# Conditional per-batch products: token tiles in pairs, on the four quarters of the TensorE array

### Which function is being tuned?

```python
# x (64, 64, 1024) f32: 64 batches, 64 channels, 1024 features
W = cond_weights[itok]                     # one of 16 matrices 64x64 per batch
y = einsum('bct,bcd->bdt', x, W)           # 4096 rows ("tokens") of 1024 features
logits = y @ W_gate + b_gate               # 8 experts
_, top_idx = top_k(logits, 2)
y_all = relu(einsum('bsd,edh->bseh', y, W_e) + b_e)
return x + take_along_axis(y_all, top_idx[..., None], axis=2).mean(axis=2)
```

### What does the change do?

A pair of token tiles is multiplied in one go, at the even tile. Each of the four batches of the pair has its 64x64 matrix in one quarter of the array (64 rows by 64 columns), so no zero blocks are multiplied; `bd` becomes `wc`, which holds just the 64 columns for each partition. Both `psO` buffers are filled by one pair, and the pair waits until both were copied out. In the odd tile the two batches come out in exchanged halves of the partitions; the number of the output row is mended with two integer operations (`to_out`).

```diff
-        bd = raw[:, 2, 0:G * P].rearrange("p (g c) -> p g c", g=G)
+        wc = raw[:, 2, 0:G * C].rearrange("p (g c) -> p g c", g=G)
...
                 def product(n):
-                    s = n % G
-                    pe.wait_ge(s_xin[s], n // G * 16 + 16)
-                    pe.wait_ge(s_bd, (n + 1) * PAIR)
-                    if n >= 2:
-                        pe.wait_ge(s_yc, n - 1)
+                    for t in range(2):
+                        pe.wait_ge(s_xin[(n + t) % G], n // G * 16 + 16)
+                    pe.wait_ge(s_bd, (n + 2) * PAIR)
+                    if n:
+                        pe.wait_ge(s_yc, n)
                     for h in range(D // BANK):
-                        last = nc.tensor.matmul(psO[n % 2][:, h * BANK:(h + 1) * BANK], bd[:, s, :],
-                                                rows[:, s, h * BANK:(h + 1) * BANK], start=True, stop=True)
-                    last.then_inc(s_y, 1)
+                        for t in range(2):
+                            s = (n + t) % G
+                            for i in range(PAIR):
+                                at = slice(i * C, (i + 1) * C)
+                                to = C * ((i + t) % 2)
+                                last = nc.tensor.matmul(
+                                    psO[t][to:to + C, h * BANK:(h + 1) * BANK], wc[at, s, :],
+                                    rows[at, s, h * BANK:(h + 1) * BANK], start=True, stop=True,
+                                    tile_position=(i * C, to), skip_group_check=True)
+                            if h == D // BANK - 1:
+                                last.then_inc(s_y, 1)
...
                 for n in range(NTILE):
-                    product(n)
+                    if n % 2 == 0:
+                        product(n)
...
-                        nc.scalar.copy(bd[at, s, C * i:C * (i + 1)],
+                        nc.scalar.copy(wc[at, s, :],
                                        cw[at, bass.ds(c, 1), :].rearrange("p o c -> p (o c)")).then_inc(s_bd, 1)
...
-                V.memset(bd, 0.0).then_inc(s_bd0, 1)
...
                 def to_out(to, src, empty):
+                    own(V.tensor_scalar(empty, src, 1, P // 2, ALU.logical_shift_right, ALU.bitwise_and))
+                    own(V.scalar_tensor_tensor(src, empty, P // 2, src, ALU.bitwise_xor, ALU.bitwise_xor))
                     own(V.tensor_scalar(empty, src, float(P), float(TOK + P), ALU.is_lt, ALU.mult))
```

More of the change, by code:

```diff
@@ L110, in build @@
         first_to = sb("first_to", [P, EARLY], U32)
-        behind = sb("behind", [P, EARLY])
+        behind = sb("behind", [P, EARLY], U32)
         part_q = sb("part_q", [P, 1])
@@ L644, in _ @@
                 act.wait_ge(s_cw, 16 * (PAIR + 1))
-                act.wait_ge(s_bd0, 2)
                 regs = [act.alloc_register(f"cond{i}") for i in range(G * PAIR)]
@@ L964, in first_out @@
                 def first_out(lo, hi):
-                    to_out(first_to[:, lo:hi], first_f[:, lo:hi], behind[:, lo:hi])
+                    to_out(first_to[:, lo:hi], first[:, lo:hi], behind[:, lo:hi])
                     dve.sem_inc(s_to, 1)
@@ L1022, in _ @@
                     at = slice(q * R, (q + 1) * R)
-                    own(V.tensor_copy(ys[at, 1, 0:COLS], ys[at, 0, q * COLS:(q + 1) * COLS].bitcast(U32)))
-                to_out(idx_row[:, :], ys[:, 1, 0:COLS], ys[:, 1, COLS:2 * COLS])
+                    own(V.tensor_copy(ys[at, 1, 0:COLS].bitcast(U32), ys[at, 0, q * COLS:(q + 1) * COLS].bitcast(U32)))
+                to_out(idx_row[:, :], ys[:, 1, 0:COLS].bitcast(U32), ys[:, 1, COLS:2 * COLS].bitcast(U32))
                 dve.sem_inc(s_idx, 1)
```

### What does the profiler show before the change?

The page is one execution under the profiler, slowest core; times in us unless marked ns, Lnnn a source line. Parts: engine busy times, 40 slices in busy tenths (PEclk is TensorE's granted clock), DMA queues, the critical chain, the costliest instruction groups (busy, mean ns, idle before and its releaser), DMA issues.

```text
span 937.7 us, 16403 instructions
## 1 busy us (share of the span) xinstructions
PE 869.2 (93%) x4102; PEld 681.5 (73%) x4103; DVE 409.4 (44%) x537; ACT 256.8 (27%) x309; POOL 515.2 (55%) x560
## 2 busy tenths in 40 slices
PE   5977677999699999999999999999999999999993
PEld 3434335788587888888888888888888888888882
DVE  3746544554465336433553355333633554333320
ACT  4534320111353115112431133213311332111220
POOL 2163455673747675765475546655576467555411
PEclk9988778999899999999999999999999999999997
DMA  9987799746798557654675458544955554544422
GB/s 326 412 329 237 251 336 323 256 140 183 176 307 225 106 124 225 165 114 104 153 222 110 97 130 244 119 89 100 275 112 108 135 143 111 104 98 91 89 46 45
DMA packets 54472, 163.23 MB, mean 174 GB/s; under 512 B 14378, under 2 KB 14986, under 8 KB 54442
## 3 DMA queue, kind: packets, MB, share of 16 engines
q0 software_dynamic: 26720, 77.79, 38.2%
q1 hardware_dynamic: 21306, 67.65, 20.9%
q10 hardware_dynamic: 6416, 17.44, 4.7%
HBM read 106.47 MB, written 70.94 MB: 189 GB/s over the span
## 4 chain that ended last, share of the span: by engine, by line
PE 77%; issue 6%; DMA 5%; DVE 4%; another core or an unknown queue 3%; POOL 2%; ACT 1%; ACTq 0%; POOLq 0%; DVEq 0%; SPq 0%
PE psO L573 72%; PE psO L509 2%; POOL rows L416 2%; PE psG L521 1%; DMA out<-rows,first_to 1%; DMA wgc<-wgc 1%; DVE turned L814 1%; DMA rows<-y_rows,idx_g 1%; DMA y_rows<-ys 1%; ACT ys L664 1%; DMA out<-ys,first_to 1%; POOL out L430 0%; DMA raw<-in_L_cond_weights 0%; POOL idx_g L412 0%
## 5 line engine op out<-in xcount | busy, mean ns | idle before, releaser
L573 PE MATMUL psO<-w_hi,a_hi 128*128 (+1 forms) x1104 | 342.9, 392 | 11.2 <-DVE a_lo L962 9.2
L573 PE MATMUL psO<-w_hi,a_lo 128*128 (+1 forms) x1104 | 340.7, 390 | 1.5 <-issue 1.5
L573 PE MATMUL psO<-w_lo,a_hi 128*128 (+1 forms) x1104 | 340.9, 390 | 0.0
L416 POOL DMA_INDIRECT rows<-y_rows,idx_g x248 | 258.2, 1041 | 108.0 <-issue 55.4
L573 PEld LDWEIGHTS psO<-w_hi,a_hi 128*128 128x128 f32 x1104 | 207.0, 188 | 56.2 <-issue 13.5
L573 PEld LDWEIGHTS psO<-w_hi,a_lo 128*128 128x128 f32 x1104 | 207.8, 188 | 44.7 <-issue 1.5
L573 PEld LDWEIGHTS psO<-w_lo,a_hi 128*128 128x128 f32 x1104 | 207.8, 188 | 43.8 <-issue 0.5
L962 DVE TENSOR_TENSOR a_lo<-ys,a_hi 128x1024 fp32r<-128x1024 f32 x62 | 75.9, 1224 | 113.4 <-ACT a_hi L700 73.6
L688 ACT ACTIVATE ys<-ys 128x1024 f32<-128x1024 f32 x33 | 35.0, 1062 | 261.2 <-DVE ys L924 252.3
L688 ACT ACTIVATE rows<-rows 128x1024 f32<-128x1024 f32 x33 | 35.0, 1062 | 251.1 <-DVE rows L924 220.7
L924 DVE TENSOR_TENSOR rows<-psO,bias 128x1024 f32<-128x1024 f32 x33 | 40.3, 1222 | 127.9 <-PE psO L573 86.9
(11 more groups left out here) (126 smaller groups left out, 342.5 us busy)
## 6 DMA issues: line engine op xcount, KB each, us to landing
raw<-in_L_ffn_W_e SPq DMA_DIRECT2D x56, 512.0 KB
rows<-in_x SPq DMA_DIRECT2D x32, 512.0 KB
y_rows<-ys ACTq DMA_DIRECT2D x32, 512.0 KB
out<-in_x SPq DMA_DIRECT2D x14, 1024.0 KB
bias<-in_L_ffn_b_e SPq DMA_DIRECT2D x8, 512.0 KB
rows<-y_rows,idx_g POOLq DMA_INDIRECT x248
raw<-in_L_ffn_W_e POOLq DMA_DIRECT2D x4, 512.0 KB, 9.9
bias<-in_L_ffn_W_e POOLq DMA_DIRECT2D x4, 512.0 KB
```

Source lines behind the costliest of these rows:

```text
L416: pool.indirect_dma_start(out=rows[:, slot, a * DQ:(a + 1) * DQ], out_offset=None, in_=y_parts, in_offset=bass.IndirectOffsetOnAxis(ap=idx ...
L573: last = nc.tensor.matmul(ps[:, h * BANK:(h + 1) * BANK], a[:, p, k * P:(k + 1) * P], w[:, bass.ds(slot + (k * H + h * BANK), BANK)], star ...
```

### How fast was the old version?

| what | value |
|---|---|
| time, median of 3 runs | 937.5 us (929.76, 937.5, 942.15) |
| profiled execution: time, span | 939.38 us, 937.7 us |
| granted TensorE clock, mean over the span | 0.966 of full speed |
| PE busy | 869.2 us (93%) x4102 |
| PE weight loads busy | 681.5 us (73%) x4103 |
| VectorE, ScalarE, GpSimd busy | 44%, 27%, 55% |
| L509, product with the batch's matrix | 72.3 us busy, 128 x 700 ns |
| L573, expert products | 342.9 + 340.7 + 340.9 us busy |
| chain that ended last: L573, L509 | 72%, 2% of the span |

### What was predicted before the run?

First stage bound by DMA until about 60 us, then by a TensorE, ScalarE and VectorE chain. Ten pairs save 14 us of TensorE; after give-backs, an estimated 5 us off the expert products' start: 932 us, range 920 to 945.

### Did it help?

The kernel now needs 1.7% more time.

The change makes the kernel slower: 951.94 us median (948.74 to 957.57) against 935.67 us (929.76 to 942.15), a ratio of 1.0171 with a 95% interval of 1.0138 to 1.0203. The profiled execution took 952.8 us, its span is 951.1 us, and the mean granted clock fell from 0.966 to 0.936.

A forecast was written before the change was run, and what follows sets the result against it.

The forecast's parts named there:

- What the change can win or lose is the moment at which the expert products begin: First stage: the chain of expert products from 141.84 us on is left alone; only its start moves, estimated 5 us earlier.
- The quarters overlap; a pair takes 2.2 us, read from the gate's 34 ns per 128 columns: Token products, first stage: 16 quarter instructions of 512 columns at the gate product's rate take 2.2 us a pair.
- quarters one after another in 7.3 us: Token products: no overlap, 16 x 454 ns, 3.6 us more a pair, time 968 us; slower by over 2% had chance 0.07.
- 1.4 us less per pair: Token products: a pair falls from 3.63 us to 2.2 us; 14 us of TensorE for ten pairs behind the DMA-saturated part.
- Given back: "a pair waits for a second copy of 1.01 us", "where pairs follow closely": First stage: both result buffers are filled together, so a closely following pair waits for one more copy of 1.01 us.
- Until about 60 us the DMA engines are full, and faster products win nothing: Start of the first stage: DMA share 1.03 at 410 GB/s, so faster products gain nothing there.
- The end of the stage waits 10.54 us, "probably a store": End of the first stage: a 10.54 us wait for no engine, probably a store, hides part of an earlier product's gain.
- Strongest way to the other side: Token products: quarters run serially, some 30 us on the path over ten pairs, 968 us; slower by over 2%: 0.07.

### Why was the prediction wrong?

The forecast was 932 us, 920 to 945, and a small gain. The kernel took 951.9 us, 1.7% more than before.

**The main cause** is the joint hand-over of two tiles, not the quarters. A pair starts only when both loads have landed and both results of the pair before have been copied out, and the first tile is signalled only at or near the end of the pair. With the full 128x128 products of before, but done in such pairs, the kernel took 950.6 us, a ratio of 1.017 (1.0117 to 1.0224), the same as the change's 1.0171. With quarters but tile by tile it took 938.1 us, 1.0045 (1.0021 to 1.007). Taken apart: with just the odd product moved forward, each tile keeping its own waits and signal, 1.0025 (1.0007 to 1.0043); with the joint wait added to that, 1.0121 (1.0081 to 1.0161); with the late signal added instead, 1.0088 (1.0061 to 1.0115). Within the joint wait, loads and copies were not tried apart.

Step by step:

- *What the change can win or lose is the moment at which the expert products begin.* That held for the change: they began at 152.9 us in place of 141.8 us, and the stretch behind them grew by only 2.3 us. It did not hold everywhere: with a third result buffer they began at 147.0 us, and the stretch behind them was 5.4 us longer than before.
- *The quarters overlap; a pair takes 2.2 us, read from the gate's 34 ns per 128 columns.* The mechanism held, and at the full granted clock the size did too: the 16 instructions of a pair took 1.95 us, where a single tile in the full array takes 1.82 to 1.98 us. The rival that was named, quarters one after another in 7.3 us, did not come about. The Trainium skill, "TensorEngine Tiling (Array Packing)", section "Tiling Modes", says that such tiles work independently; the 1.95 us agree.
- *1.4 us less per pair.* Half of this step failed. The granted clock over the first 60 us fell from 0.94 to 0.72, and a pair at a granted clock of 0.50 (1.2 GHz, half of 2.4 GHz) takes 3.69 us, as much as two full tiles at the full clock (3.63 us). Of the 16 pairs six took 3.69 us and three 1.95 us. The pairs that started at 18.5, 25.4 and 46.5 us ran at the low clock after TensorE had stood still for 5.2, 3.2 and 2.3 us, waiting for copies or loads. With two more full-array products behind each pair, whose result nobody reads, the clock rose to 0.89 and the time was 952.2 us, so a higher clock bought with added work does not bring the time back. What the lower clock by itself adds to the loss is not shown.
- **Given back: "a pair waits for a second copy of 1.01 us", "where pairs follow closely". This is the step that failed.** The price of filling both buffers together was put at one copy, and the wait for both loads and the late signal at nothing. In the trace the engines take turns: a product of 3.69 us, a copy, the store's issue and the copies of the next weights, the second copy, then the next product, 6.9 us per pair where two tiles had taken 4.1 us at the same place. With full products, the joint wait alone made the ratio 1.0121 and the late signal alone 1.0088, where the moved odd product without them gave 1.0025. The Trainium skill, "TensorEngine Tiling (Array Packing)", section "Performance Considerations", warns that packing the array makes TensorE faster but not the emptying of PSUM; here a copy is 1.01 us in both kernels.
- *Until about 60 us the DMA engines are full, and faster products win nothing.* This was taken as if nothing could be lost there either. In this kernel loads are requested on the products' signals and stores after the copies, so a later signal or copy leaves the DMA engines less to move: 378 GB/s became 322 GB/s over the first 60 us, and their share 0.98 became 0.91. The copies are 7.6 us behind at tile 4, 2.6 us at tile 7, 14.1 us at tile 12 and 4.7 us at tile 17, and the gap of 16.0 us up to tile 18 (4.9 us before) puts the lag up to 15.8 us. Between tiles 7 and 12 it grew beside a load of 11.65 us and a gate product that ended at 51.3 us and was acted on at 57.2 us, during GpSimd's table scatters. How much each of these adds to the total was not taken apart.
- *The end of the stage waits 10.54 us, "probably a store".* Not settled. The copy that ends this wait starts at 135.58 us, though its product had ended at 127.9 us. The wait stands beside a row of twelve indirect DMAs of GpSimd (118.1 to 133.3 us) and a stretch in which the DMA engines are full. After the change ScalarE waits 12.0 us for the same tile, so this wait hid nothing of the loss.
- *Strongest way to the other side.* It was sought in the quarters. The joint filling of both buffers, which the text itself named as a price, was that way, and no time was worked out for it as a way to lose.

A third result buffer alone did not bring the time back (949.1 us, 1.0137, 1.0088 to 1.0186); in that kernel the loads are still waited for together and the signals still come late. With it and with GpSimd's scatters of two groups held apart the kernel took 944.9 us, 1.0092 (1.0067 to 1.0116), still over the kernel before. What TensorE's held-up stretches beside the scatters add to the total is not settled: they shortened by 9.4 us with two buffers and by 11.1 us with three when the scatters were held apart, and the medians by 3.5 and 4.2 us, with overlapping intervals, and the kernel with just the odd product moved forward, which has such a stretch of 11.7 us, lost next to nothing.

### What carries over to other kernels?

Doing two tiles as one unit halves the number of hand-overs, and with two buffers that is the end of double buffering: write down the cycle as product, copy, copy, product, and compare it with what the stage is bound by, before counting what the product saves. Where full DMA engines set the pace, ask not only what a faster product wins but what a later request for a transfer loses: here 378 GB/s became 322 GB/s. And look at the granted clock behind longer gaps: here a product in quarters, half as long at the full clock, took 3.69 us after such gaps, the time that two full products had taken.

### What did the runs show of the hardware?

- Four quarters run side by side: 16 instructions of 64x64 by 512 columns took 1.95 us at a granted clock of 1.00 (2.4 GHz) and 3.69 us at 0.50 (1.2 GHz), where 8 full-array instructions for the same two tiles took 3.63 us at the full clock.
- Beside rows of GpSimd's indirect table scatters (about 1.27 us from one to the next) TensorE's instructions came a few at a time, some 0.7 us apart, and a finished product's signal took effect late: a gate product that ended at 51.3 us was acted on by ScalarE at 57.2 us, and a pair that ended at 85.6 us was acted on by SyncE and ScalarE at 92.8 us, 1.0 us after the last of 16 scatters (91.8 us). With the two groups held apart, eight scatters each, the gap between the copies of tiles 17 and 18 was 6.5 us in place of 16.0 us. Why TensorE is held up the traces don't show.
